# Turning normalised tiles for a linear layer: a transposing DMA within SBUF in place of TensorE

## The diff under test

From the third tile on (`BY_PE = 2`), SP issues one transposing DMA for each tile, from `xs` to `xt`, as soon as the tile is split and its half of `xt` has been read; TensorE's turn, ScalarE's copy and VectorE's subtraction are left out for these tiles. The split of the next tile and the tile's linear layer wait for the DMA's semaphore `xt_in`, and `xn` is overwritten only when the split of the tile before is done.

```diff
@@ -73,6 +73,7 @@
 FIRST_TILES = 7
 PLAN = 32
 EARLY = 4
+BY_PE = 2
 W2AT = DK * FF
 WB = 2 * PIECES * D
 LO = PIECES * D
@@ -420,6 +421,7 @@
         xt_done = sem("xt_done")
         xt_hi_done = sem("xt_hi_done")
         xt_lo_done = sem("xt_lo_done")
+        xt_in = sem("xt_in")
         y_lo_done = sem("y_lo_done")
         y_ready = sem("y_ready")
         y_ready_b2 = sem("y_ready_b2")
@@ -678,6 +680,11 @@
                 sp.dma_start(cw_rows[rows, :], zero_row[:, 0:NE]).then_inc(spare_in, 16)
                 sp.dma_start(acc_rows[rows, :], zero_row).then_inc(spare_in, 16)
             sp.dma_start(b_row[:], ln_b.partition_broadcast(P)).then_inc(lnb_in, 16)
+            for m in range(BY_PE, NT):
+                at = m % 2 * 2 * D
+                sp.wait_ge(xs_done, m + 1)
+                sp.wait_ge(lin_done, m - 1)
+                sp.dma_start_transpose(xt[:, at:at + 2 * D].rearrange("p (b k) -> p b k", k=P), xs).then_inc(xt_in, 16)
             sp.wait_ge(hs_lo_done, AGAIN)
             sp.dma_start(t[:, 0:AGAIN * D].rearrange("p (r d) -> p r d", d=D),
                          x[0:AGAIN * P, :].rearrange("(r p) d -> p r d", p=P)).then_inc(x_again0, 16)
@@ -754,7 +761,9 @@
             def xs_hi(m):
                 act.wait_ge(xn_done, m + 1)
                 if m:
-                    act.wait_ge(xt_done, m)
+                    act.wait_ge(xt_done, min(m, BY_PE))
+                if m > BY_PE:
+                    act.wait_ge(xt_in, 16 * (m - BY_PE))
                 a.activation(xs[:, 0:D], xn, ACT.Copy).then_inc(xs_hi_done, 1)
 
             def raw_out(w):
@@ -778,6 +787,8 @@
                                  ).then_inc(count_hi_read, 1)
 
             def xt_hi(m):
+                if m >= BY_PE:
+                    return
                 act.wait_ge(xt_done, m + 1)
                 a.activation(xt[:, m % 2 * 2 * D:m % 2 * 2 * D + D], xt_ps, ACT.Copy).then_inc(xt_hi_done, 1)
 
@@ -1040,6 +1051,8 @@
                 step.link(newton(rstd5[:, cs], var5[:, cs], q5[:, cs], step))
 
             def xn_of(m):
+                if m:
+                    dve.wait_ge(xs_done, m)
                 v.tensor_scalar(xn, t[:, m * D:(m + 1) * D], mv5[:, m, 0:1], rstd5[:, m:m + 1],
                                 ALU.subtract, ALU.mult).then_inc(xn_done, 1)
 
@@ -1656,7 +1673,9 @@
             def linear(m, quarter, out=lin_ps):
 
                 if quarter == 0:
-                    pe.wait_ge(xt_lo_done, m + 1)
+                    pe.wait_ge(xt_lo_done, min(m + 1, BY_PE))
+                    if m >= BY_PE:
+                        pe.wait_ge(xt_in, 16 * (m - BY_PE) + 16)
                     if m and out is lin_ps:
                         pe.wait_ge(lin_read, m)
                 per = 2 * DK // QUARTERS
```

## The computation

```python
x_n = layernorm(x)                               # (1250, 1024)
h = x_n @ W.T + b                                # the linear layer
deg = zeros(1250).at[row].add(1.0)               # edges, with self loops
norm = deg[row] ** -0.5 * deg[col] ** -0.5
x = x + segment_sum(norm[:, None] * h[col], row) # aggregation
x_n = layernorm(x)
top_w, top_idx = top_2(x_n @ router_w.T + router_b)
...                                              # eight experts, then layernorm
```

## The kernel as it stood

| | before |
|---|---|
| time, median of 3 runs | 656.46 us (655.33 to 658.19) |
| the profiled execution's own time | 656.9 us |
| its span in the profile | 654.8 us |
| PE busy | 559.6 us (85%) |
| DVE busy | 487.1 us (74%) |
| ACT busy | 247.8 us (38%) |
| chain that ended last | PE 70%, DVE 16%, DMA 5%, issue 4% |

### Its profile

The page is one execution under the profiler, slowest core; times in us unless marked ns, Lnnn a source line. Parts: engine busy times, 40 slices in busy tenths (PEclk is TensorE's granted clock), DMA queues, the critical chain, the costliest instruction groups (busy, mean ns, idle before and its releaser), DMA issues.

```text
span 654.8 us, 12794 instructions
## 1 busy us (share of the span) xinstructions
PE 559.6 (85%) x3848; PEld 311.5 (48%) x3849; DVE 487.1 (74%) x1301; ACT 247.8 (38%) x374; POOL 207.7 (32%) x200
## 2 busy tenths in 40 slices
PE   1598999989989999999485999999999999999300
PEld 0243455545544455555374465656565655555100
DVE  8998967786614678889887677877786868574297
ACT  4333333323325224344452334343434343321380
POOL 2740000000000025565755353535353535141131
PEclk9989999999999999999778899999999999999755
DMA  5694000000000823444656496969696969364879
GB/s 208 210 376 194 3 2 2 2 2 3 2 2 13 330 108 135 152 167 152 201 135 228 140 280 198 259 222 242 237 252 224 240 233 242 125 103 129 224 233 276
DMA packets 35052, 106.16 MB, mean 162 GB/s; under 512 B 8978, under 2 KB 9391, under 8 KB 34992
## 3 DMA queue, kind: packets, MB, share of 16 engines
q1 hardware_dynamic: 24912, 73.86, 30.3%
q0 software_dynamic: 8896, 27.38, 20.1%
q10 hardware_dynamic: 1184, 4.20, 1.9%
HBM read 71.75 MB, written 33.67 MB: 161 GB/s over the span
## 4 chain that ended last, share of the span: by engine, by line
PE 70%; DVE 16%; DMA 5%; issue 4%; ACT 2%; DVEq 1%; POOL 1%; POOLq 0%; SPq 0%; ACTq 0%
PE ps L1864 6%; PE ps L1747 6%; PE ps L1748 6%; PE ps L1865 6%; PE ps L1866 6%; PE ps L1843 5%; PE ps L1845 5%; PE ps L1844 5%; PE ps L1671 4%; PE ps L1672 4%; PE ps L1673 4%; PE ps L1825 3%; PE ps L1617 3%; PE ps L1598 2%; DVE oh_all L1028 2%
## 5 line engine op out<-in xcount | busy, mean ns | idle before, releaser
L513 POOL TENSOR_TENSOR work<-work 128x1024 f16<-128x1024 f32 x9 | 19.2, 2131 | 222.4 <-ACT work L872 222.4
L606 POOL DMA_INDIRECT acc_rows<-work,ids_out x24 | 52.2, 2177 | 107.1 <-DVE work L1472 107.1
L1747 PE MATMUL ps<-wbufs,rows_and_counts 128*128 128x512 f16 x200 | 75.8, 379 | 0.5 <-DVE wbufs L1252 0.5
L1748 PE MATMUL ps<-wbufs,rows_and_counts 128*128 128x512 f16 x200 | 75.8, 379 | 0.0
L1843 PE MATMUL ps<-rows_and_counts,wbufs 128*128 128x336 f16 (+2 forms) x256 | 74.8, 298 | 0.8 <-DVE rows_and_counts L1410 0.8
L1864 PE MATMUL ps<-wbufs,rows_and_counts 128*128 x192 | 73.8, 384 | 1.7 <-issue 1.3
L1845 PE MATMUL ps<-rows_and_counts,wbufs 128*128 128x336 f16 (+2 forms) x256 | 74.8, 298 | 0.0
L1844 PE MATMUL ps<-rows_and_counts,wbufs 128*128 128x336 f16 (+2 forms) x256 | 74.8, 298 | 0.0
L1425 DVE SCALAR_TENSOR_TENSOR wbufs<-stage,wbufs 128x1024 f16<-128x1024 f32 x56 | 67.2, 1219 | 10.2 <-ACT wbufs L899 9.6
L1865 PE MATMUL ps<-wbufs,rows_and_counts 128*128 x192 | 73.8, 384 | 0.0
L1866 PE MATMUL ps<-wbufs,rows_and_counts 128*128 x192 | 73.7, 384 | 0.0
(11 more groups left out here) (305 smaller groups left out, 1105.0 us busy)
## 6 DMA issues: line engine op xcount, KB each, us to landing
stage<-wst_in SPq DMA_DIRECT2D x72, 512.0 KB, 6.2
acc_rows<-work SPq DMA_DIRECT2D x10, 512.0 KB
x_rows<-work SPq DMA_DIRECT2D x10, 512.0 KB
t<-x_in SPq DMA_DIRECT2D x1, 4096.0 KB, 14.1
wbufs<-b_in ACTq DMA_DIRECT2D x8, 512.0 KB
wbufs<-acc_rows SPq DMA_DIRECT2D x8, 512.0 KB, 6.2
t<-x_in SPq DMA_DIRECT2D x1, 3072.0 KB, 10.1
t<-x_in SPq DMA_DIRECT2D x1, 2048.0 KB, 7.7
```

Source lines behind the costliest of these rows:

```text
L1747: mm(o, ct_hi[:, cs], hs[:, at:at + HALF], start=(m == 0), stop=False, skip_group_check=True)
L1748: mm(o, ct_hi[:, cs], hs[:, D + at:D + at + HALF], start=False, stop=False, skip_group_check=True)
```

## On the chip

The kernel now needs 1.6% less time.

| | before | after |
|---|---|---|
| time, median | 656.44 us | 646.67 us (646.44 to 647.8) |
| ratio | | 0.9844, 95% interval 0.9827 to 0.986 |
| the profiled execution's own time | 656.9 us | 647.8 us |
| its span in the profile | 654.8 us | 646.1 us |

The account below looks back on a forecast made before the run. The prediction took TensorE to set the pace where the change acts, with one looser step. It summed 656.5 - 7.1 (turns) - 1 (copy and subtraction) = 648.4 us, the DMA costing nothing, and predicted 648.5 us, range 643 to 690.

Parts of the forecast that it names:

- First term: TensorE's eight turns of 16 matmuls, each 0.89 us on the chain of waits, go: 8 x 0.89 = 7.1 us saved.
- Second term: ScalarE's copy and VectorE's subtraction go, counting only in the looser step (122 to 142 us): 1 us allowed.
- The DMA: 512 KB a tile between split and linear layer: 12.7 us available, plain DMA 6.2; up to twice that costs nothing.
- the danger that the prediction named: Turning within SBUF takes say 20 us a tile; some seven tiles start 6.4 us later, about 701 us; slower: 0.30.
- The page cited: 1309 ns for a DMA's turn of one block; sixteen in a row estimated at 20.9 us, giving about 708 us.

## Afterwards

### Why the prediction came near with wrong terms

The prediction gave 648.5 us: the old time less 7.1 us for TensorE's eight turns and 1 us for ScalarE's copy and VectorE's subtraction. The kernel came out at 646.67 us. Tiles are counted from 0 here, and the time at which the aggregation's first matmul starts, which is read from one profiled execution of each kernel, serves as the yardstick. An output copy is ScalarE's copy of the linear layer's output for one tile.

- **Main cause.** The linear layer's stage ends 8.9 us earlier, since three engines lost the second half of each tile's preparation and the DMA that took it over lies in slack. Putting back all that work on scratch while the DMA goes on gave 655.54 us, the old time (ratio 0.9988, 0.997 to 1.0006), and moved the aggregation's first matmul from 204.4 to 213.4 us. TensorE's own time and the relief of the other two engines have about half each (4.7 and 4.2 us). The single step with the statistics of the last four tiles, in which VectorE is busiest, became 4.2 us shorter (20.46 to 16.24 us between two output copies).
- **First term: 7.1 us were forecast for the turns, 4.7 measured.** With only their matmuls put back the kernel took 652.05 us and the aggregation began 4.7 us later; with all but the matmuls put back it began 4.8 us sooner than with everything. The step that failed was to multiply 0.89 us by the eight pieces that the chain of waits showed. A piece of the chain is worth its length only as long as no other engine is next in line. In the step with the statistics VectorE sets the pace of the changed kernel, and with only the turns put back that of tile 6 cost nothing there. The turn of tile 9 was worth nothing either: the stretch between the output copies of tiles 7 and 8, in which it lies, took 19.56 us before and 19.85 after. Without it TensorE waits 0.48 us for ScalarE's copy of the last counts, so only 0.26 us were won at that place, and the linear layer's matmuls behind it took 0.46 us longer, at the lower of TensorE's two clock levels for more of them (the granted clock over the stretch was 0.91 with that turn and 0.83 without).
- **Second term: 1 us was forecast for the copy and the subtraction, some 4.2 measured.** With them and their waits put back but no matmul of the turn, the aggregation began 4.2 us later (651.58 us in all). The prediction had seen that the step with the statistics matters (3.4 us of the delay arise there, 1.0 us up to the output copy of tile 1, and the other steps take 0.1 off), and counted idle time of TensorE there. What it missed is VectorE's order: the subtraction stood ahead of the last tiles' statistics and waited until TensorE had come to the turn and ScalarE had copied; in the kernel before VectorE stood idle 2.79 us there. With the work and the waits put back the statistics began at 126.83 us, with the work alone at 123.92, in the changed kernel at 122.33. How much of the 4.2 us is the work and how much the waits is only estimated, at some 1.5 and 2.7: with the work alone the aggregation began 3.2 us late, but TensorE's clock also fell there (0.79 over 8 us, where it was 1.00 in the changed kernel), in the longest of four executions.
- **The DMA: right, with the margin read at a generous tile.** The prediction allowed 12.7 us between split and use, from tile 8; the trace after has 12.7 us there (161.85 to 174.59), and the DMA lands in 4.3. Tile 6 has only 10.3 us, so twice a plain DMA's 6.2 us, which the prediction held to cost nothing, would not have fitted there; no run tried that length. With two turns in a row for each tile the time stayed at 647.38 us; with four, some 19 us from split to landing, it was 683.62 us. So the danger that the prediction named, a DMA slower than the slack, is real and did not occur. Its price, landing less 13.6 us for each of seven tiles, would be 5.4 us a tile at 19 us; TensorE waited 4.4 us each time (31.1 us in all). The price left out the clock: the granted clock from 80 us to the aggregation's start was 0.90 in place of 0.97, and TensorE was busy 8.8 us longer with the same matmuls.
- **The page cited.** The Trainium skill ("VectorE: DVE Perf Modes", the three transpose paths) has 1309 ns for one block of 128x128. Sixteen blocks landed in 4.3 us here, 0.27 us a block, so either they overlap or each takes less; an estimate of 20.9 us from sixteen of the page's blocks in a row was far off. The Trainium skill ("Advanced Engine Details and Errata", X-Bar Transpose (TRN2)) calls transposing DMAs as fast as regular ones; the trace agrees as far as it goes, with 4.3 us for a tile turned within SBUF beside 6.0 us for a plain load of the same 512 KB from outside it. No run here copies a tile within SBUF without turning it.

The two errors nearly cancelled (2.4 us too much, 3.2 too little), so that the total came close by luck.

### What to carry to other kernels

Work that feeds a stage one tile ahead can move to a slow engine for nothing, as long as it lands inside the slack between the producer's end and the consumer's start; read both times from the timeline, at the tile with the least slack (here tile 6 with 10.3 us, where tile 8 has 12.7), and compare them with the landing. When a piece is taken off the chain, ask which engine sets the pace next: the piece is worth only the distance to it. An instruction that waits for another engine also delays the independent work behind it in its engine's order: here the statistics began 2.9 us later with the waits than with the same work without them, and by the estimate that was worth more than the work.

### What the runs showed of the hardware

- A transposing DMA of 128x2048 16-bit elements within SBUF landed in 4.2 to 4.7 us while TensorE worked at full clock next to it, at 0.18 of the DMA engines' time and some 35 GB/s over a step of 16 us. With turn, copy and subtraction all in place the aggregation began at 213.4 us with the DMAs and at 213.3 without.
- TensorE's granted clock fell in the same stretch of every kernel, during the hundred one-column matmuls of the degrees or behind them, where TensorE is idle for 1.25 us or more. Over the stretch between the output copies of tiles 7 and 8 it was 0.91 in the three kernels with the turn of tile 9 ahead of those matmuls, and 0.82 or 0.83 in three without it. That taking the turn off TensorE lowered the clock is not shown: the kernel with two DMAs in a row has no such turn either, had 0.91, and took 20.00 us for the stretch, as it stood idle 2.08 us behind those matmuls in place of 1.25. What set the clock there stays open. The windows before, after and with two DMAs in a row:

```profile
182.62:202.18 19.56, 17.14 (x179) 9.32 (x180) 2.79 (x4) 4.45 (x6) 0.00 (x0) 0.91 0.01 2
```

```profile
173.42:193.27 19.85, 16.95 (x163) 8.64 (x164) 1.56 (x3) 3.44 (x6) 0.00 (x0) 0.83 0.15 28
```

```profile
172.99:192.99 20.00, 16.27 (x163) 8.40 (x164) 1.56 (x3) 3.43 (x5) 0.00 (x0) 0.91 0.35 54
```

Some of the linear layer's matmuls behind that idle time run at the lower of the two levels, 1.2 GHz (granted clock 0.50), before and after. The turn of tile 9 in the kernel before, and the degrees' matmuls with their wait in the changed kernel:

```profile
189.94 1.06 PE L1598 MATMUL ps<-ident,work 128*128 128x128 f16 x16
190.84 2.64 PE L1722 MATMUL ps<-ones,rows_and_counts 128*128 128x1 f16 x100
```

```profile
181.39 2.72 PE L1741 MATMUL ps<-ones,rows_and_counts 128*128 128x1 f16 x100 [0.48 <-ACT rows_and_counts L786]
```

So of the turn's 0.89 us some went into a wait for ScalarE and some into matmuls at the lower level.
